# One transfer per tile for rows and ids, five row buffers, and the last batch's stacking issued from POOL

## The chip, the core and the metric

The kernel runs on one core of a Trainium2 chip. A core has five engines with their own instruction queues: PE (TensorE, matmuls), DVE (VectorE), ACT (ScalarE), POOL (GpSimd) and SP (SyncE, here a queue that only issues transfers). Queues wait for each other by semaphores, and each queue runs strictly in its own order, so an instruction that waits holds up everything behind it on its queue. The metric is device time in microseconds (us) of one execution; lower is better.

## The reference, cut to what matters

Two transformer layers on x, 4 batches of 256 tokens, 256 features, all fp32. Each layer adds an attention term and a feed-forward term to x.

```python
x = x + _L0_attn_ref(xn, ...) + _L0_ffn_ref(xn, ...)      # xn = layernorm(x)
x = x + _L1_attn_ref(xn, ...) + _L1_ffn_ref(xn, ...)      # xn = layernorm(x)

def _L1_ffn_ref(x, gate_kernel, wi_0, wi_1, wo):          # 8 experts, the best 2 of each token
    gate_logits = jnp.einsum('bsd,de->bse', x, gate_kernel)
    top_k_weights, top_k_indices = jax.lax.top_k(gate_logits, 2)
    ...
    h = jax.nn.silu(h0) * h1 * combine_w[..., None]
    out = jnp.einsum('bsem,emd->bsd', h, wo)
```

The attention of the second layer is a linear attention by chunks of 128 tokens, for 16 heads of 16 features: scores of q and k times a decay table, plus a carried state.

## The kernel before, in words

**Stages.** For each batch b the first layer runs; beside batch b of the first layer runs batch b-1 of the second layer's attention (`two_layers`). That leaves the second layer's attention of the last batch (b = 3) and the whole expert stage for the end. The two run together there: the expert stage is a loop over tiles, and pieces of the last batch's attention stand at fixed places in it.

**The expert stage.** A token is computed only by its two experts. `scatter(b)` on POOL copies each normalized token row with its id to two places of the DRAM area `xs_scratch`, which is sorted by expert; a row there is 256 values and one id (ROW = 257). After the last batch DVE works out a list of TILES = 23 tiles of 128 rows: `row_at` (where a tile's rows begin) and `expert_at` (which expert's weights). Then for each tile k:

- SP, `tile_in(k)`: the rows into buffer `xs[k % XS]`, XS = 4, and by a second transfer of 4 bytes per partition the ids into column k of `back`. Both add to the semaphore `xs_in{k % XS}`, so PE waits for both. A buffer is free when PE has transposed tile k - XS (`xt_ps`). The start row is read from `row_at` into a register (`value_load`, a TENSOR_LOAD and two register operations) ahead of the transfer: the first XS at once, ahead of any transfer, each later one just ahead of its own.
- PE, round k of its loop: `tile_hidden(k)` (L839, four matmuls, two of them 512 columns), then the transpose back of tile k-1 (L848), `tile_out(k-2)` (L857), and `tile_turn(k+2)`, the transpose of the rows of tile k+2 (L830). ACT and DVE work on the results between (L1148 and L1547 on the hidden values, L1551 copies the turned ones; ACT's copy of the output of tile k is `y_sb`).
- POOL, `tile_scatter(k)` (L424): when `y_sb` of tile k is there, an indirect transfer writes its rows to `ys_scratch` at the ids in `back[:, k]`.

At the end SP waits for all of these, reads `ys_scratch` back, DVE adds, and SP stores.

**The stacking.** To keep fp32 accuracy with bf16 matmuls, q and k are split into three bf16 parts, `qk_sp[:, s]`, s = 0, 1, 2, and copied on the chip to six places each of `k_hat1` and `q_hat1`: 12 transfers of 128 KB for a batch, in three pieces: six when part 0 is there (semaphore `qt_hi`, by ACT), four for part 1 (`qk1_step`, by DVE's L1449), two for part 2 (`qk1_sp`, by DVE's L1452). Piece s is `stacked1(it, s)`, on SP (L295). For the last batch the three pieces stand between `tile_in(4)` and `tile_in(5)`, between `tile_in(5)` and `tile_in(6)`, and between `tile_in(6)` and `tile_in(7)`.

**The last batch's attention in PE's rounds.** `b_turn_qk` in round 0, `b_state` in round 2 (L758), `b_inter` in round 5 (L765), the first `b_score` (L778) in round 6 just behind `tile_hidden(6)`; it waits for all 12 stacking transfers. DVE's `b_parts` pieces stand in its rounds 2, 3 and 4, and `b_state` in round 5.

Names that share memory show under one name in the profile: `arena` holds the four row buffers and the attention's tiles, `q_hat` the tile stage's `y_sb`, `g_sb` and others, `k_hat` and `arena` the transposed rows.

Of the kernel before, what the change touches and what calls it, by code (L numbers as in the profile page):

```python
# [65 lines left out]
KEPT = 4 * EW  # L66
XS = 4
FILLS = 9
# [16 lines left out]
def build(nc, A, out):  # L85
    with ExitStack() as ctx:
# [77 lines left out]
        def part(at, n=512):  # L164
            return arena[:, at:at + n]
# [32 lines left out]
        half = q_hat[:].rearrange("p h t -> p (h t)").bitcast(F32)  # L198
        xs = [part(2 * NJ * ROW + D * i, D) for i in range(XS)]
        xs_t = [part(2 * NJ * ROW + D * XS, D), k_hat[:].rearrange("p g t -> p (g t)").bitcast(F32)]  # L200
        s_sb, g_sb, g_t, y_sb = ([half[:, D * (2 * k + i):D * (2 * k + i + 1)] for i in range(2)] for k in range(4))
# [67 lines left out]
        def _(sp):  # L269
# [91 lines left out]
            def tile_in(k, at):  # L361

                if k >= XS:
                    sp.wait_ge(S["xt_ps"], k - XS + 1)
                sp.dma_start(xs[k % XS], xs_dram[bass.ds(at, P), 0:D]).then_inc(S[f"xs_in{k % XS}"], 16)
                sp.dma_start(back[:, k:k + 1].bitcast(F32), xs_dram[bass.ds(at, P), D:ROW], allow_slow_non_contiguous=True).then_inc(S[f"xs_in{k % XS}"], 16)

# [4 lines left out]
            for k in range(TILES):  # L372
                tile_in(k, first_rows[k] if k < XS else tile_rows(k))
                if XS <= k < XS + 3:
                    stacked1(B, k - XS)
            for i in range(2):
# [11 lines left out]
        def _(pool):  # L388
            pool.memset(padding[:, 0:D], 0.0).then_inc(S["padding"], 1)
            pool.iota(padding[:, D:ROW].bitcast(I32), [[1, 1]], base=2 * NTOK, channel_multiplier=1).then_inc(S["padding"], 1)  # L390
            pool.iota(own[:], [[2 * T, B], [1, 2 * NJ]], base=0, channel_multiplier=2 * NJ).then_inc(S["own"], 1)
            for dst, name in ((bv_b, "bv"), (br_b, "br")):
# [15 lines left out]
            def scatter(b):  # L408

                pool.wait_ge(S["xn1"], b + 1)  # L410
                pool.wait_ge(S["own"], 1)
                pool.tensor_copy(kept[b][:, :, 1, 0:D], kept[b][:, :, 0, 0:D]).then_inc(S["kept"], 1)
                pool.tensor_copy(kept[b][:, :, :, D].bitcast(I32), own[:, 2 * b * NJ:2 * (b + 1) * NJ].rearrange("p (j i) -> p j i", j=NJ)).then_inc(S["kept"], 1)
                pool.wait_ge(S["kept"], 2 * (b + 1))
                pool.wait_ge(S["at_row"], b + 1)
                for j in range(NJ):
                    for i in range(2):
                        pool.indirect_dma_start(xs_dram, bass.IndirectOffsetOnAxis(ap=at_row[:, 2 * (b * NJ + j) + i:2 * (b * NJ + j) + i + 1], axis=0),
                                                kept[b][:, j, i, :], None).then_inc(S[f"scattered{b % 2}"], 16)

            def tile_scatter(k):

                pool.wait_ge(S["y_sb"], k + 1)
                pool.indirect_dma_start(ys_dram, bass.IndirectOffsetOnAxis(ap=back[:, k:k + 1], axis=0), y_sb[k % 2], None, bounds_check=2 * NTOK - 1, oob_is_err=False).then_inc(S[f"y_out{k % 2}"], 16)  # L424
# [28 lines left out]
            for name in SOON:  # L453
                pool.dma_start(consts[name][:], A["c_" + name]).then_inc(S["c1_in"], 16)
            pool.wait_ge(S["w_hi"], 3)
# [22 lines left out]
            for b in range(1, B):  # L478
# [6 lines left out]
                scatter(b - 1)  # L485
            scatter(B - 1)
            for k in range(TILES):
                tile_scatter(k)


        @block.tensor
        def _(pe):
# [64 lines left out]
            def a_mask(b, first=False):  # L557

                if first:
                    pe.wait_ge(S["c1_in"], 16 * len(SOON))  # L560
                    pe.wait_ge(S["ones"], 3)
# [206 lines left out]
            def b_score(b, n):  # L768

                j, four = divmod(n, 4)  # L770
                if n == 0:
                    pe.wait_ge(S["q1_in"], (b + 1) * QK_IN)
                    pe.wait_ge(S["k1_in"], (b + 1) * QK_IN)
# [50 lines left out]
            def tile_turn(k):  # L824

                pe.wait_ge(S[f"xs_in{k % XS}"], 32 * (k // XS + 1))
                if k >= 1:
# [389 lines left out]
        def _(dve):  # L1217
# [298 lines left out]
            def tile_counts():  # L1516

                q = S["counts_step"]
                dve.wait_ge(S["counted"], 1)
# [6 lines left out]
            def tile_lists():  # L1526

                q = S["lists_step"]
                dve.wait_ge(S["listed"], 1)
# [3 lines left out]
                ts(left, each, -float(P), float(NTOK), ALU.mult, ALU.add).then_inc(q, 1)  # L1533
                dve.wait_ge(q, 1)
                dve.tensor_reduce(sums[:, 0, :], before, AX.X, ALU.add)
                tt(rest, before, left.unsqueeze(1).to_broadcast([1, TILES, E]), ALU.mult).then_inc(q, 1)
                dve.wait_ge(q, 2)
                dve.tensor_reduce(sums[:, 1, :], rest, AX.X, ALU.add).then_inc(q, 1)
                dve.wait_ge(q, 3)
                ts(expert_at[:, 0:TILES], sums[:, 0, :], float(E - 1), float(EW), ALU.min, ALU.mult)  # L1540
# [97 lines left out]
            dve.wait_ge(S["c0_in"], 16 * (len(EARLY) - 1))  # L1638
            dve.wait_ge(S["b_in"], 16 * 2)
            a_rope(0, True)  # L1640
# [232 lines left out]
```

## Time and profile before

| | us |
|---|---|
| three runs | 414.26, 413.91, 410.44 |
| their median | 413.91 |
| the profiled execution | 411.19 |
| its span, first to last instruction | 409.4 |
| PE busy in it | 333.3 (81%) |
| DVE / ACT / POOL busy | 257.1 / 149.7 / 108.7 |

The span has three parts: two_layers and what leads to it until about 275 us, the last batch's routing until 292 us, and the tile loop from 294 to 392 us; the rest reads back, adds and stores. How to read the views: a row of a timeline is start, duration, engine, line, operation, tiles and in brackets the idle time of that engine just before it with what ended it; rows of one line that follow each other are merged (x3). L226 is line 226 of the kernel before. "PEclk" is the granted TensorE clock as a share of 2.4 GHz. SPq is SP's queue issuing.

### The profile page before, as it was taken

Reading aid. Unit: us, or ns where it says so; the run is one execution under the profiler, and the core shown is the slowest. Engines: PE = TensorE matmul, PEld = TensorE weight load, DVE = VectorE, ACT = ScalarE, POOL = GpSimd, SP = SyncE. Lnnn points to the kernel's source line nnn. Section 1 sums busy time; section 2 is a strip of 40 time slices with the busy share of each in tenths; the row PEclk is TensorE's granted clock in tenths of the full one; section 3 lists DMA queues with packets and bytes.
Section 4 is the critical chain, followed back from the end, with each engine's and each line's share of the span. In section 5 each row is a group of like instructions: output and inputs, shape, how many; then the busy total and the mean of one; then the engine's idle time right before and its main releaser. Section 6 shows DMA issues by size and latency. Waiting matters only on the chain.

```text
span 409.4 us, 6534 instructions
## 1 busy us (share of the span) xinstructions
PE 333.3 (81%) x2256; PEld 234.7 (57%) x2256; DVE 257.1 (63%) x691; ACT 149.7 (37%) x270; POOL 108.7 (27%) x122
## 2 busy tenths in 40 slices
PE   1854888779999989988989988988786799989920
PEld 0832563668773768873677872477552455656510
DVE  4688736378878797888787881678721344362316
ACT  2611337335356323546424345503141223333300
POOL 3574430017312015504011713002110111222220
PEclk9985999899999999999999998999998899999975
DMA  7970029699772300065300057070229321221025
GB/s 247 374 225 4 0 85 292 173 301 279 242 107 62 85 2 0 2 110 98 76 14 2 2 78 128 2 303 32 77 48 147 86 76 53 73 65 39 28 105 203
DMA packets 39936, 44.25 MB, mean 108 GB/s; under 512 B 8157, under 2 KB 36783, under 8 KB 39776
## 3 DMA queue, kind: packets, MB, share of 16 engines
q1 hardware_dynamic: 36592, 37.74, 36.1%
q0 software_dynamic: 2624, 5.96, 4.6%
q8 instruction: 19, 0.31, 0.3%
q10 hardware_dynamic: 688, 0.13, 0.3%
q14 instruction: 13, 0.11, 0.1%
HBM read 19.19 MB, written 15.64 MB: 85 GB/s over the span
## 4 chain that ended last, share of the span: by engine, by line
PE 52%; DVE 25%; DMA 9%; issue 5%; ACT 4%; SPq 4%; ACTq 1%; DVEq 0%; POOLq 0%
PE bank L226 17%; PE bank L839 10%; DVE nm L1372 4%; PE bank L857 4%; PE bank L792 3%; SPq L295 3%; PE bank L671 3%; DMA q_hat<-qk_sp 2%; PE bank L620 2%; PE bank L660 2%; PE bank L505 2%; DMA back<-xs_scratch 2%; DMA arena<-ys_scratch 2%; PE bank L778 2%; PE bank L499 2%
## 5 line engine op out<-in xcount | busy, mean ns | idle before, releaser
L450 POOL TENSOR_TENSOR h_lo<-arena,h_hi 128x512 fp32r<-128x512 f32 x16 | 20.5, 1281 | 115.9 <-ACT h_hi L1021 115.8
L1372 DVE TENSOR_REDUCE nm<-bank 128x2 f32<-128x512 f32 x64 | 40.6, 683 | 11.1 <-PE bank L620 10.9
L424 POOL DMA_INDIRECT ys_scratch<-q_hat,back x23 | 22.8, 990 | 82.9 <-ACT q_hat L1021 80.0
L226 PE MATMUL bank<-t_hi,w_hi 128*128 128x256 f32 x120 | 39.2, 327 | 6.7 <-ACT ex L1035 2.7
L1547 DVE TENSOR_TENSOR q_hat<-bank,q_hat 128x256 f32<-128x256 f32 x23 | 9.7, 424 | 54.8 <-ACT q_hat L1148 54.8
L1021 ACT ACTIVATE arena<-bank 128x512 f32<-128x512 f32 (+2 forms) x48 | 24.2, 506 | 33.1 <-PE bank L792 12.2
L226 PE MATMUL bank<-t_lo,w_hi 128*128 128x256 f32 x120 | 34.8, 290 | 0.0
L226 PE MATMUL bank<-t_hi,w_lo 128*128 128x256 f32 x120 | 34.4, 287 | 0.0
L1574 DVE TENSOR_TENSOR arena<-bank,c_decay 128x512 f32<-128x512 f32 x32 | 21.7, 688 | 15.4 <-PE bank L778 15.4
L226 PE MATMUL bank<-w_hi,h_hi 128*128 128x256 f32 x96 | 29.9, 311 | 0.8 <-DVE h_lo L1302 0.4
L499 PE MATMUL bank<-w_hi 128*128 128x512 f32 x112 | 30.4, 406 | 0.0
L226 PEld LDWEIGHTS bank<-t_hi,w_hi 128*128 128x128 f32 x120 | 24.0, 200 | 9.2 <-ACT ex L1035 3.6
L620 PE MATMUL bank<-k_hat,q_hat 96*128 96x256 bf16 x128 | 22.1, 284 | 8.0 <-DVE nm L1372 7.3
L226 PE MATMUL bank<-w_lo,h_hi 128*128 128x256 f32 x96 | 27.9, 291 | 0.0
L226 PE MATMUL bank<-w_hi,h_lo 128*128 128x256 f32 x96 | 27.8, 289 | 0.0
L660 PE MATMUL bank<-q_hat,k_hat 98*128 98x512 bf16 x64 | 23.3, 398 | 4.8 <-ACT ex L1058 2.2
L839 PE MATMUL bank<-ex,arena 128*128 x48 | 26.1, 671 | 1.3 <-ACT k_hat L1021 1.3
L1058 ACT ACTIVATE ex<-bank 128x512 f32<-128x512 f32 x36 | 20.3, 595 | 17.6 <-PE bank L660 17.4
L857 PE MATMUL bank<-ex,q_hat 128*128 x92 | 24.1, 385 | 0.8 <-ACT q_hat L1021 0.7
L226 PE MATMUL bank<-w_hi,t_hi 128*128 128x256 f32 (+2 forms) x80 | 22.5, 282 | 1.8 <-DVE t_lo L1302 1.8
L226 PEld LDWEIGHTS bank<-t_lo,w_hi 128*128 128x128 f32 x120 | 23.9, 199 | 0.3
L226 PEld LDWEIGHTS bank<-t_hi,w_lo 128*128 128x128 f32 x120 | 23.8, 198 | 0.0
(226 smaller groups left out, 797.2 us busy)
## 6 DMA issues: line engine op xcount, KB each, us to landing
xs_scratch<-q_hat SPq DMA_DIRECT2D x9, 1028.0 KB, 12.9
q_hat<-qk_sp SPq DMA_DIRECT2D x48, 128.0 KB, 3.6
ex<-in_experts SPq DMA_DIRECT2D x8, 768.0 KB, 10.9
k_hat<-qk_sp SPq DMA_DIRECT2D x24, 128.0 KB, 3.6
arena<-xs_scratch SPq DMA_DIRECT2D x23, 128.0 KB, 2.0
ex<-in_w SPq DMA_DIRECT2D x2, 1024.0 KB, 7.4
arena<-ys_scratch SPq DMA_DIRECT2D x4, 512.0 KB, 5.9
c_decay<-in_c_decay POOLq DMA_DIRECT2D x1, 1024.0 KB, 7.0
```

The source lines that it names most:

```text
L226: ins = pe.matmul(dst, lhs[a], rhs[b], start=first and i == 0, stop=last and i == 2, skip_group_check=True)
L424: pool.indirect_dma_start(ys_dram, bass.IndirectOffsetOnAxis(ap=back[:, k:k + 1], axis=0), y_sb[k % 2], None, bounds_check=2 * NTOK - 1, o ...
L450: pool.tensor_tensor(out=h_lo[:, i % 2, :], in0=hm[i % 2], in1=h_hi[:, i % 2, :].bitcast(F32), op=ALU.subtract).then_inc(S["h_lo"], 1)
L499: pe.matmul(dst[:, :], w_hi[:, 0:P], w_hi[:, 0:512], start=True, stop=True)
L620: last = pe.matmul(bank[3 * (h % 2)][:, j * T:(j + 1) * T], q_hat[0:KS, slot(h), j * P:(j + 1) * P], k_hat[0:KS, h // HPG, :], start=True, ...
L660: pe.matmul(bank[3 * (n % 2)][:, :], k_hat[0:KM, g, kt * P:(kt + 1) * P], q_hat[0:KM].rearrange("p (h g) t -> p h g t", g=G)[:, 2 * quarte ...
L839: last = pe.matmul(made[k % 2][:, :], xs_t[k % 2][:, c * P:(c + 1) * P], ex[:, bass.ds(at + 2 * c * D, 2 * D)], start=c == 0, stop=c == NC ...
L857: last = pe.matmul(bank[4][:, 0:D], g_t[k % 2][:, c * P:(c + 1) * P], ex[:, bass.ds(at + (4 + c) * D, D)], start=c == 0, stop=c == NC - 1)
L1021: act.activation(dst, src, cp).then_inc(S[done], 1)
L1058: act.activation(ring[n % 7], bank[3 * (n % 2)][:], ACT.Exp, scale=1.0 / HD).then_inc(S["probs"], 1)
L1372: dve.tensor_reduce(nm[:, :, slot(h):slot(h) + 1], bank[3 * (h % 2)][:].rearrange("p (j t) -> p j t", j=NJ), AX.X, ALU.max).then_inc(S["ma ...
L1574: tt(ring1[n % 3].rearrange("p (h t) -> p h t", h=4), bank[5 + n % 2][:].rearrange("p (h t) -> p h t", h=4), consts["decay"][:, four * 4:( ...
```

## The change

- XS becomes 5, a row buffer is 257 wide, and `tile_in(k)` is one transfer of 257 values per row. The row buffers and the first of the two transposed-row tiles had shared `arena`; that tile moves into `narrow`.
- POOL gets `tile_back(k)`: it waits for tile k's rows and copies the id column into `back[:, k]`. `tile_back` runs two tiles ahead of `tile_scatter`. SP's transfer into a used buffer now waits for this copy too (semaphore `back`).
- The last batch's three stacking pieces leave SP. POOL issues them as `last_stacked(0)`, `(1)`, `(2)` behind `tile_scatter(0)`, `(1)`, `(2)`, on one semaphore `last_in`, for which the first `b_score` of the last batch waits.
- Semaphores are merged to make room: `own` into `padding`, `c1_in` into `b_in` (so DVE's first `a_rope` also waits for two small constants that POOL loads), `counts_step` and `lists_step` into `tiles_step`.

```diff
-XS = 4
+XS = 5
...
-        xs = [part(2 * NJ * ROW + D * i, D) for i in range(XS)]
-        xs_t = [part(2 * NJ * ROW + D * XS, D), k_hat[:].rearrange("p g t -> p (g t)").bitcast(F32)]
+        xs = [part(2 * NJ * ROW + ROW * i, ROW) for i in range(XS)]
+        xs_t = [narrow[:, D:2 * D], k_hat[:].rearrange("p g t -> p (g t)").bitcast(F32)]
...
                 if k >= XS:
                     sp.wait_ge(S["xt_ps"], k - XS + 1)
-                sp.dma_start(xs[k % XS], xs_dram[bass.ds(at, P), 0:D]).then_inc(S[f"xs_in{k % XS}"], 16)
-                sp.dma_start(back[:, k:k + 1].bitcast(F32), xs_dram[bass.ds(at, P), D:ROW], allow_slow_non_contiguous=True).then_inc(S[f"xs_in{k % XS}"], 16)
+                    sp.wait_ge(S["back"], k - XS + 1)
+                sp.dma_start(xs[k % XS], xs_dram[bass.ds(at, P), :]).then_inc(S[f"xs_in{k % XS}"], 16)
...
                 tile_in(k, first_rows[k] if k < XS else tile_rows(k))
-                if XS <= k < XS + 3:
-                    stacked1(B, k - XS)
...
+            def tile_back(k):
+
+                pool.wait_ge(S[f"xs_in{k % XS}"], 16 * (k // XS + 1))
+                pool.tensor_copy(back[:, k:k + 1], xs[k % XS][:, D:ROW].bitcast(I32)).then_inc(S["back"], 1)
+
             def tile_scatter(k):
 
+                pool.wait_ge(S["back"], k + 1)
                 pool.wait_ge(S["y_sb"], k + 1)
...
+            def last_stacked(s):
+
+                name, count = (("qt_hi", 2), ("qk1_step", 2), ("qk1_sp", 1))[s]
+                pool.wait_ge(S[name], B * count)
+                if s == 0:
+                    pool.wait_ge(S["s1_ps"], (B - 1) * 8)
+                for hat, parts, src in ((k_hat1, K_PARTS, qk_sp[:, s, 2 * T:4 * T]), (q_hat1, Q_PARTS, qk_sp[:, s, 0:2 * T])):
+                    for i in range(NPART):
+                        if parts[i] == s:
+                            pool.dma_start(hat[i * HD:(i + 1) * HD].rearrange("d (h c) t -> d h (c t)", h=HPG), src).then_inc(S["last_in"], 16)
+
+            tile_back(0)
+            tile_back(1)
             for k in range(TILES):
+                if k + 2 < TILES:
+                    tile_back(k + 2)
                 tile_scatter(k)
+                if k < 3:
+                    last_stacked(k)
...
-                if n == 0:
+                if n == 0 and b == B - 1:
+                    pe.wait_ge(S["last_in"], 2 * QK_IN)
+                elif n == 0:
                     pe.wait_ge(S["q1_in"], (b + 1) * QK_IN)
                     pe.wait_ge(S["k1_in"], (b + 1) * QK_IN)
...
-                pe.wait_ge(S[f"xs_in{k % XS}"], 32 * (k // XS + 1))
+                pe.wait_ge(S[f"xs_in{k % XS}"], 16 * (k // XS + 1))
...
-            dve.wait_ge(S["b_in"], 16 * 2)
+            dve.wait_ge(S["b_in"], 16 * (2 + len(SOON)))
             a_rope(0, True)
```

What stands on SP's queue from tile 4 to tile 6, before. TENSOR_LOAD and the ISA rows at L359 are the register load of a tile's start row, L365 its rows, L366 its ids, L295 the stacking; `arena` is the row buffer:

```order
L365 DMA arena<-xs_scratch 128x256
L366 ISA
L366 DMA back<-xs_scratch 128x1
L295 DMA k_hat<-qk_sp 16x8x512 [waits s1_ps,qt_hi]
L295 DMA k_hat<-qk_sp 16x8x512 x2
L295 DMA q_hat<-qk_sp 16x8x512 x3
L359 TENSOR_LOAD row_at
L359 ISA x2
L365 ISA [waits xt_ps]
L365 DMA arena<-xs_scratch 128x256
L366 ISA
L366 DMA back<-xs_scratch 128x1
```

The same place in the changed kernel, where L366 is the one transfer of a tile:

```order
L366 DMA arena<-xs_scratch 128x257
L359 TENSOR_LOAD row_at
L359 ISA x2
L366 ISA [waits back,xt_ps]
L366 DMA arena<-xs_scratch 128x257
L359 TENSOR_LOAD row_at
L359 ISA x2
L366 ISA [waits back,xt_ps]
L366 DMA arena<-xs_scratch 128x257
```

Nothing stands between the tiles' transfers any more, and each waits for PE's transpose and POOL's id copy of the tile that had the buffer.

POOL's queue before, from the last batch's scatter to its end:

```order
L418 DMA xs_scratch<-arena,at_row 9216x257 [waits at_row,kept]
L418 DMA xs_scratch<-arena,at_row 9216x257 x3
L424 DMA ys_scratch<-q_hat,back 2176x256 [waits y_sb] x23
L86 UNCONDITIONAL_BRANCH
```

POOL's queue now, from the id copy of tile 2 (L422) over the first two scatters (L428) and stacking pieces (L500):

```order
L422 COPY back<-arena 128x1 [waits xs_in2]
L428 DMA ys_scratch<-q_hat,back 2176x256 [waits y_sb,back]
L500 DMA k_hat<-qk_sp 16x8x512 [waits s1_ps,qt_hi]
L500 DMA k_hat<-qk_sp 16x8x512 x2
L500 DMA q_hat<-qk_sp 16x8x512 x3
L422 COPY back<-arena 128x1 [waits xs_in3]
L428 DMA ys_scratch<-q_hat,back 2176x256 [waits y_sb,back]
L500 DMA k_hat<-qk_sp 16x8x512 [waits qk1_step]
L500 DMA k_hat<-qk_sp 16x8x512
L500 DMA q_hat<-qk_sp 16x8x512 x2
```

The 12 stacking transfers stand between POOL's first three scatters and behind them, and the id copies between those.

## Rows read from the trace of the kernel before

**Rows 1.** Chain that ended last, in order of time: start us, us, what.

```profile
291.02 0.26 SPq L359
291.79 0.36 SPq L365
...
309.27 3.91 DMA back<-xs_scratch
...
314.27 3.34 PE bank L839 x4
...
322.17 1.98 DMA back<-xs_scratch
...
325.08 3.61 PE bank L839 x4
```

**Rows 2.** Timeline of SP's queue, from the first stacking piece on.

```profile
304.04 1.86 SPq L295 DMA_DIRECT2D k_hat<-qk_sp  x3
305.95 1.90 SPq L295 DMA_DIRECT2D q_hat<-qk_sp  x3
308.74 0.34 SPq L365 DMA_DIRECT2D arena<-xs_scratch  x1
...
320.23 0.60 SPq L295 DMA_DIRECT2D q_hat<-qk_sp  x1
321.64 0.34 SPq L365 DMA_DIRECT2D arena<-xs_scratch  x1
```

**Rows 3.** Timeline of PE: two waits for rows, and round 6.

```profile
308.91 1.03 PE L857 MATMUL bank<-ex,q_hat 128*128 x4
313.22 0.44 PE L830 MATMUL bank<-c_ident_f,arena 128*128 128x128 f32 x2 [3.28 <-DMA back<-xs_scratch]
...
324.20 0.44 PE L830 MATMUL bank<-c_ident_f,arena 128*128 128x128 f32 x2 [2.15 <-DMA back<-xs_scratch]
324.47 0.61 PE L765 MATMUL bank<-arena 128*128 128x128 f32 x4
...
328.52 0.39 PE L778 MATMUL bank<-q_hat,k_hat 96*128 96x128 bf16 x4
...
330.28 1.94 PE L839 MATMUL bank<-ex,k_hat 128*128 x4
```

**Rows 4.** Stretches: length, PE, PEld, DVE, ACT, POOL busy, PEclk, DMA share, GB/s.

```profile
90.84:93.00 2.16, 2.16 (x18) 2.02 (x19) 1.88 (x4) 1.65 (x2) 0.96 (x1) 1.00 1.12 298
314.50:318.00 3.50, 3.50 (x7) 1.58 (x7) 0.00 (x0) 0.37 (x1) 0.00 (x0) 0.54 0.45 58
325.00:327.00 2.00, 2.00 (x4) 0.92 (x4) 0.00 (x0) 0.44 (x2) 0.00 (x0) 0.50 0.49 132
376.43:379.45 3.02, 3.02 (x13) 1.86 (x13) 1.35 (x5) 1.04 (x4) 0.98 (x1) 1.00 0.01 1
```

**Rows 5.** Timeline of PE: the start of the stretch at 90.84.

```profile
90.84 0.35 PE L226 MATMUL bank<-w_hi,t_hi 128*128 128x256 f32 x1 [1.50 <-DVE t_lo L1302]
```

**Rows 6.** Timeline of POOL: a plain transfer, a copy, indirect transfers, scatter 0.

```profile
15.57 0.54 POOL L460 DMA_DIRECT2D c_cos<-in_c_cos  x1
...
276.08 0.19 POOL L413 COPY arena<-own 128x4 int32<-128x4 int32 x1
...
284.51 0.97 POOL L418 DMA_INDIRECT xs_scratch<-arena,at_row  x1 [0.30 <-issue]
...
305.67 1.09 POOL L424 DMA_INDIRECT ys_scratch<-q_hat,back  x1 [17.33 <-ACT q_hat L1021]
```

**Rows 7.** SP's stacking transfers to `k_hat`, 303 to 322 us: issue to landing.

```profile
DMA to landing us min/median/max: 3.2/3.5/4.0
```

**Rows 8.** Timelines of DVE and ACT: `a_rope`, ACT's output copy of tile 0, part 2.

```profile
17.29 0.48 DVE L1324 SCALAR_TENSOR_TENSOR ex<-bank,c_bqk,ex 128x256 f32<-128x256 f32 x1 [0.79 <-PE bank L226]
...
304.48 0.38 ACT L1021 ACTIVATE q_hat<-bank 128x256 f32<-128x256 f32 x1 [0.18 <-PE bank L857]
...
318.39 1.22 DVE L1452 TENSOR_TENSOR qk_sp<-arena,qk_sp 128x1024 bf16<-128x1024 f32 x1
```

More of the change, by code:

```diff
@@ L390, in _ @@
             pool.iota(padding[:, D:ROW].bitcast(I32), [[1, 1]], base=2 * NTOK, channel_multiplier=1).then_inc(S["padding"], 1)
-            pool.iota(own[:], [[2 * T, B], [1, 2 * NJ]], base=0, channel_multiplier=2 * NJ).then_inc(S["own"], 1)
+            pool.iota(own[:], [[2 * T, B], [1, 2 * NJ]], base=0, channel_multiplier=2 * NJ).then_inc(S["padding"], 1)
             for dst, name in ((bv_b, "bv"), (br_b, "br")):
@@ L410, in scatter @@
                 pool.wait_ge(S["xn1"], b + 1)
-                pool.wait_ge(S["own"], 1)
+                pool.wait_ge(S["padding"], 3)
                 pool.tensor_copy(kept[b][:, :, 1, 0:D], kept[b][:, :, 0, 0:D]).then_inc(S["kept"], 1)
@@ L453, in _ @@
             for name in SOON:
-                pool.dma_start(consts[name][:], A["c_" + name]).then_inc(S["c1_in"], 16)
+                pool.dma_start(consts[name][:], A["c_" + name]).then_inc(S["b_in"], 16)
             pool.wait_ge(S["w_hi"], 3)
@@ L559, in a_mask @@
                 if first:
-                    pe.wait_ge(S["c1_in"], 16 * len(SOON))
+                    pe.wait_ge(S["b_in"], 16 * (2 + len(SOON)))
                     pe.wait_ge(S["ones"], 3)
@@ L1516, in tile_counts @@
             def tile_counts():
-                q = S["counts_step"]
+                q = S["tiles_step"]
                 dve.wait_ge(S["counted"], 1)
@@ L1526, in tile_lists @@
             def tile_lists():
-                q = S["lists_step"]
+                q = S["tiles_step"]
                 dve.wait_ge(S["listed"], 1)
@@ L1533, in tile_lists @@
                 ts(left, each, -float(P), float(NTOK), ALU.mult, ALU.add).then_inc(q, 1)
-                dve.wait_ge(q, 1)
+                dve.wait_ge(q, 3)
                 dve.tensor_reduce(sums[:, 0, :], before, AX.X, ALU.add)
                 tt(rest, before, left.unsqueeze(1).to_broadcast([1, TILES, E]), ALU.mult).then_inc(q, 1)
-                dve.wait_ge(q, 2)
+                dve.wait_ge(q, 4)
                 dve.tensor_reduce(sums[:, 1, :], rest, AX.X, ALU.add).then_inc(q, 1)
-                dve.wait_ge(q, 3)
+                dve.wait_ge(q, 5)
                 ts(expert_at[:, 0:TILES], sums[:, 0, :], float(E - 1), float(EW), ALU.min, ALU.mult)
```

## The prediction

> **What bounds the kernel now.** I read the 40 slices of the page first: PE is at 8 or 9 tenths almost everywhere, except for one dip in the second half and the tail. Then the chain that ended last, in order of time. In the tile loop it is nearly all PE, but between 304 and 325 us it leaves PE twice for a transfer of a tile's ids, and in front of each stands SP's stacking [rows 1]. The timeline of PE shows these as its two longest waits of the second half: 3.28 us before 313.22 and 2.15 us before 324.20, both at L830, the transpose of a new tile's rows (tiles 5 and 7) [rows 3]. SP's queue shows why: it can't send for tile 5 until it has waited for q and k's first part (304.04) and issued six transfers; tile 5's rows go out only at 308.74, and those of tile 7 only at 321.64, behind two transfers (the second at 320.23) that waited for DVE's last part, L1452, done at 319.61 [rows 2, 8]. The buffers had long been free. So the stall is head-of-line blocking on SP, and it costs a second time: after each wait the granted clock is 0.54 (314.5 to 318) and 0.50 (325 to 327), that is the 1.2 GHz level, where an undisturbed round has 1.00 [rows 4]. The four matmuls of `tile_hidden` take 3.34 and 3.61 us there instead of the 1.94 of round 7 [rows 1, 3].
>
> **One transfer per tile.** It removes 23 id transfers. The chain names them as what PE waited for, but only because they are issued behind the rows, 0.5 us later. In the steady loop nobody waits for them, so that is worth nothing there. At the start the saving is spent: SP reads the fourth start row at 291.02, 0.26 us for the load and about as much for its register operations, and only then issues the first rows, at 291.79 [rows 1]. With five buffers it reads five first, so the first rows leave some 0.5 us later, and the missing id transfer gives about the same back. I count 0. Nothing hides it; its error is a few tenths.
>
> **The two stalls go.** SP now sends for tiles 5, 6 and 7 as soon as the transposes of tiles 0, 1 and 2 and the id copies are done, before 304. Round 3: its L857 group begins at 308.91 and takes 1.03, and the transpose adds little [rows 3], so round 4 starts at 310.1 and not at 314.27 [rows 1]: 4.2 us. Round 4 at full clock is 3.02 us, the length of the last stretch, which is exactly one steady round [rows 4]: round 5 starts at 313.1. Round 5 is 3.02 plus L765, about 0.6 [rows 3]: round 6 starts at 316.7. Its `tile_hidden` ends at 318.6, and from the first L778 to the next L839 it was 330.28 - 328.52 = 1.76 [rows 3], so without any new wait round 7 starts at 320.4 instead of 330.28. **Gross gain 9.9 us.** From there on PE is busy without a gap at full clock in both kernels, with the same instructions, and the gain is carried to the end.
>
> **The new wait.** L778 in round 6 needs all 12 stacking transfers. Before, it had slack: the last was issued at 320.23, landed some 3.5 later [rows 2, 7], and was needed at 328.52. Now PE wants them at 318.6 and POOL's queue decides. POOL must first do scatter 0, which starts at 305.67, 0.8 after ACT's `y_sb` at 304.86, and takes 1.09 [rows 6, 8]: stacking starts at 306.8, 2.8 us later than SP's 304.04. Let c be the cost of one stacking issue on POOL. Behind the six come an id copy and scatter 1 (0.19, again 0.8 to its start, 1.0: 2.0 us), four issues, 2.0 us again, two issues. The last issue starts at 306.8 + 4.0 + 11c = 310.8 + 11c; with a landing of 3.2 [rows 7] all have landed at 314.0 + 11c. PE waits 11c - 4.6. The data are there in time: DVE's last part, L1452, ended 2.0 us after the `tile_hidden` of round 4 (314.27 + 3.34 = 317.61, and 319.61) [rows 1, 8], so it comes near 314, ahead of POOL's last piece for any c of 0.5 or more.
>
> What is c? No POOL row has this shape. A plain POOL transfer takes 0.54 [rows 6]; SP issues three stacking transfers in 1.91 us, 0.64 each [rows 2]; the upper bound is POOL's indirect form, 0.97 in itself and 1.27 with the idle time ahead of it [rows 6]. The form is plain, so I take 0.60, between the first two: **a wait of 2.0 us**. A wait of 1.50 was followed by full clock, one of 2.15 by 0.50 [rows 3, 4, 5]; 2.0 lies between. I take full clock, and keep for the range what half clock cost in round 6: 330.28 - 325.08 = 5.2 us against 1.9 + 1.76, so 1.6.
>
> What else queues behind POOL: id copies hold back SP's transfers for tiles 8 and 9. With c = 0.60 the copy of tile 3 is done near 311, tile 8's rows are needed near 319; hidden. Copies cost 0.2 on an engine that is mostly idle.
>
> The Trainium skill, "DMA: Bandwidth & Descriptors", section "Issuing engines are not separate DMA queues", says that issuing from several engines only saves the sequencer's time to start a transfer, usually small beside the transfer. By that rule the 12 issues at 0.64, 7.7 us of SP's queue, would be most of what can be won, and the traffic stays. The rows disagree: what is saved is mostly SP's waits for the parts, which held up tiles whose buffers were free. Where they agree is traffic: tile 5's ids took 3.91 behind six stacking transfers, tile 7's 1.98 [rows 1]. In the new order tile 5's rows are in before the stacking starts.
>
> The same page gives about 1 us to the first byte from GpSimd and 0.6 us from sync (section "Specifications"). By that the landing would be 0.4 us later and the wait 2.4 instead of 2.0. No row here compares the two in a quiet stretch, and the sum above doesn't use it.
>
> **The merged semaphores.** DVE's first `a_rope` now waits for two constants too, which POOL issues ahead of those of 15.57 us; it starts at 17.29 behind PE [rows 6, 8]. Nothing; if they were late, the first layer would start late by as much.
>
> **Sum.** 0 at the start, -9.9 from the stalls and clock, +2.0 for the wait: -7.9 us. The profiled execution takes 411.19, so 403.3. That execution is below the median of the runs (413.91) and above the lowest (410.44); the mean of all four is 412.45. I apply the difference to that mean: **404.5 us**.
>
> **Rivals.**
> 1. *Longer wait, and the clock falls after it.* c from 0.62 to 0.8: a wait of 2.2 to 4.2, plus 1.6 for half clock in what follows. The gain is 6.1 to 4.1; 406.4 to 408.4. For it: SP needs 0.64 for the stacking form and 0.34 of issue for a tile's rows [rows 2], so the form has a price, and POOL has not issued it before. Against: nothing but the 0.54 of the flat form.
> 2. *POOL issues at the duration of its indirect form*, c = 0.98: a wait of 6.2, gain 9.9 - 6.2 - 1.6 = 2.1; 410.4.
> 3. *The other side: the stacking is later than before.* At the indirect form with its idle time, c = 1.27, the wait is 9.4 and the sum 9.9 - 9.4 - 1.6 = -1.1: 413.6. It loses from c = 1.17 on, and by over 1% from c = 1.55 on. The mechanism is the one moved queue: PE stands at L778, and POOL's own scatters 1 and 2 are late behind the stacking.
> 4. *The change doesn't do what it says*: PE still waits at L830 for tiles 5 or 7, because id copies on POOL hold buffers. The buffer of tile 5 needs only the copy of tile 0, so against. It would leave 3 to 5 us of the 9.9.
>
> **How the numbers follow.** Forecast (short wait, full clock) 0.50, its own range 401 to 407; rival 1 0.22; rival 2 0.10; rival 3 0.08; rival 4 0.05; 0.05 for what I don't see. A measurement here tells about 1% (4.1 us) from no change. Faster by over 1%: the forecast, most of rival 1 and half of rival 4, and some of the rest: 0.77. Within 1%: rival 2, part of rivals 1, 3 and 4: 0.17. Slower: c above 1.5, or a wait that I don't see: 0.06. Range: the low end is the lowest run less the gross gain, 410.44 - 9.9 = 400.5; the high end takes in rival 2, 411.
>
> **What would show it.** Right: L830 in rounds 3 and 5 without waits; L839 of round 4 at about 1.9 us and PEclk 1.00 from 306 to 318; SP's transfers for tiles 5 to 7 issued before 304; POOL's 12 stacking rows in groups of 6, 4 and 2 with 0.5 to 0.65 each; a wait of 1 to 3 us at the first L778. Wrong: stacking rows of 1 us, a wait there over 4 us, PEclk 0.5 behind it, or first rows issued later than 292.5. A difference before 275 us would be something that I have no term for.

## The result, and the profile after

The changed kernel takes **410.14 us** (median of 20 runs, 407.41 to 412.08), the kernel before 413.01 (20 runs, 410.1 to 415.77). The ratio is 0.9932, with a 95% interval of 0.9906 to 0.9958: faster by 2.9 us, where the prediction had 7.9 and 404.5 us. The difference is clear of the noise but below 1% (4.1 us), a case to which the prediction gave a chance of 0.17. The time lies inside the range given (400.5 to 411), at its slow end. One execution of e8 below, at 415.74 us, was in a slower state, and its median and ratio leave it out.

| | before | after |
|---|---|---|
| median, us | 413.01 | 410.14 |
| profiled execution, us | 411.19 | 409.41 |
| its span, us | 409.4 | 407.6 |
| hidden(3) to hidden(7), us | 23.41 | 19.05 |
| hidden(7) to the end, us | 79.1 | 78.2 |

hidden(k) stands here and below for the first matmul of `tile_hidden(k)`. In the before profile hidden(3) is at 306.87:

```profile
306.87 1.98 PE L839 MATMUL bank<-ex,k_hat 128*128 x4 [0.38 <-issue]
```

The stretch between hidden(3) and hidden(7) holds all that the change moves around the stacking; it needs no common zero of time, which matters since the profiled executions reach the tile loop at different times (below). Behind hidden(7) the two don't differ by more than chance: a second profile of before has 78.0 us there.

The timeline of PE in the changed kernel (start, us, line, operation, tiles, and in brackets the wait ahead with what ended it); L862 is `tile_hidden`, L853 the transpose of a new tile's rows, L801 the first `b_score`, L786 `b_inter`:

```profile
298.46 3.20 PE L862 MATMUL bank<-ex,narrow 128*128 x4 [0.71 <-ACT k_hat L1044]
...
310.37 1.98 PE L862 MATMUL bank<-ex,k_hat 128*128 x4
...
313.27 0.38 PE L853 MATMUL bank<-c_ident_f,arena 128*128 128x128 f32 x2
313.49 1.88 PE L862 MATMUL bank<-ex,narrow 128*128 x4
...
316.51 1.88 PE L862 MATMUL bank<-ex,k_hat 128*128 x4
...
319.51 0.38 PE L853 MATMUL bank<-c_ident_f,arena 128*128 128x128 f32 x2
319.73 0.70 PE L786 MATMUL bank<-arena 128*128 128x128 f32 x4
320.79 1.98 PE L862 MATMUL bank<-ex,narrow 128*128 x4 [0.36 <-ACT k_hat L1044]
326.18 0.46 PE L801 MATMUL bank<-q_hat,k_hat 96*128 96x128 bf16 x4 [3.41 <-DMA q_hat<-qk_sp]
...
329.42 2.12 PE L862 MATMUL bank<-ex,k_hat 128*128 x4
```

Both waits of [rows 3] are gone: the L853 rows of 313.27 and 319.51 have no bracket. Round 4 has the length of an undisturbed round (313.49 to 316.51, 3.02 us), and the four matmuls of `tile_hidden` take 1.88 us in rounds 4 and 5. In their place stands one wait, 3.41 us ahead of the first score, and it ends with a stacking transfer, `q_hat<-qk_sp`. The chain that ended last shows what led to it:

```profile
309.47 1.02 POOL ys_scratch L428
310.49 1.66 POOL k_hat L500 x3
312.15 1.75 POOL q_hat L500 x3
...
313.94 0.21 POOL back L422
...
314.70 1.05 POOL ys_scratch L428
315.76 1.09 POOL k_hat L500 x2
...
318.26 1.06 POOL ys_scratch L428
319.32 0.56 POOL k_hat L500
319.88 6.25 DMA q_hat<-qk_sp
...
326.18 0.46 PE bank L801 x4
```

POOL issues three stacking transfers in 1.66 us, 0.55 each; scatters 1 and 2 and id copies stand between the pieces. The last transfer is issued at 319.88 and takes 6.25 us to land. All twelve, from 303 to 326 us (issue to landing, minimum, median, maximum):

```profile
DMA to landing us min/median/max: 3.1/5.1/6.3
```

Before it was 3.2/3.5/4.0 [rows 7], but that holds only for the six `k_hat` transfers, which lead each piece: for the `q_hat` transfers of that trace the profile gives no landing. The one trace with the stacking on SP that has all twelve is that of e6 (below), where they are spread over 12 us. Its answer for SP's L295:

```profile
DMA to landing us min/median/max: 3.2/3.9/5.2
```

Within the first piece the two engines are alike: 3.1 to 5.3 us from POOL here, 3.2 to 5.2 from SP in e6. They part behind it, where the last transfer lands in 3.32 us in e6 and in 6.25 here. The stretches (length, PE, PEld, DVE, ACT, POOL busy, PEclk, DMA share, GB/s) show the cause and the second cost:

```profile
310.50:326.20 15.70, 11.93 (x45) 6.66 (x46) 5.25 (x12) 3.89 (x11) 10.60 (x19) 1.00 0.98 162
...
326.00:330.00 4.00, 3.82 (x17) 3.13 (x18) 1.36 (x3) 0.75 (x2) 0.00 (x0) 0.57 0.09 28
```

From the first stacking issue until PE goes on, 15.7 us, the DMA engines are at a mean share of 0.98: 0.46 in the first 1.5 us, then 0.87 to 1.16 in each 2 us. Behind the wait the granted clock is 0.57, the 1.2 GHz level for most of it, and from the first score to hidden(7) it takes 3.24 us (326.18 to 329.42) where before it took 1.76 (328.52 to 330.28, [rows 3]).

### The profile page after: what moved, and what is told of

It is laid out like the page before. It is cut to its first block, busy times and chain, and to the rows that moved or that the text cites. A ratio compares the mean times of both kernels' runs of the same rounds, so it can differ in the third digit from the quotient of the medians.

```text
span 407.6 us, 6528 instructions
## 1 busy us (share of the span) xinstructions
PE 336.2 (82%) x2256; PEld 237.8 (58%) x2256; DVE 257.1 (63%) x691; ACT 149.5 (37%) x270; POOL 120.0 (29%) x157
## 4 chain that ended last, share of the span: by engine, by line
PE 53%; DVE 24%; DMA 8%; issue 5%; ACT 4%; POOL 2%; SPq 2%; ACTq 1%; POOLq 0%; DVEq 0%
PE bank L226 18%; PE bank L862 9%; PE bank L880 4%; DMA q_hat<-qk_sp 4%; DVE nm L1395 4%; PE bank L641 3%; PE bank L815 3%; PE bank L692 3%; PE bank L520 2%; PE bank L681 2%; PE bank L526 2%; PE bank L801 2%; DVE rs L1261 2%; SPq L295 1%; PE bank L871 1%
## 5 line engine op out<-in xcount | busy, mean ns | idle before, releaser
L428 POOL DMA_INDIRECT ys_scratch<-q_hat,back x23 | 22.9, 997 | 62.3 <-ACT q_hat L1044 56.8
L226 PE MATMUL bank<-w_hi,h_hi 128*128 128x256 f32 x96 | 30.8, 321 | 0.8 <-DVE h_lo L1325 0.4
L520 PE MATMUL bank<-w_hi 128*128 128x512 f32 x112 | 31.3, 416 | 0.0
L641 PE MATMUL bank<-k_hat,q_hat 96*128 96x256 bf16 x128 | 23.2, 295 | 7.6 <-DVE nm L1395 6.3
L1044 ACT ACTIVATE arena<-bank 128x512 f32<-128x512 f32 (+2 forms) x36 | 19.8, 549 | 26.1 <-PE bank L815 12.2
L862 PE MATMUL bank<-ex,narrow 128*128 x48 | 24.2, 628 | 1.1 <-ACT k_hat L1044 1.1
```

Source lines behind the costliest of these rows:

```text
L226: ins = pe.matmul(dst, lhs[a], rhs[b], start=first and i == 0, stop=last and i == 2, skip_group_check=True)
L520: pe.matmul(dst[:, :], w_hi[:, 0:P], w_hi[:, 0:512], start=True, stop=True)
L641: last = pe.matmul(bank[3 * (h % 2)][:, j * T:(j + 1) * T], q_hat[0:KS, slot(h), j * P:(j + 1) * P], k_hat[0:KS, h // HPG, :], start=True, ...
L862: last = pe.matmul(made[k % 2][:, :], xs_t[k % 2][:, c * P:(c + 1) * P], ex[:, bass.ds(at + 2 * c * D, 2 * D)], start=c == 0, stop=c == NC ...
L1044: act.activation(dst, src, cp).then_inc(S[done], 1)
```

## The experiments

All kernels start from the changed one. In the table "loop" is hidden(3) to hidden(7) of the profiled execution; e4 and e5 leave transfers out, so what they compute for the last batch is not of use. The medians are of three to six executions.

| | edit | median us | ratio to before | loop us | wait at the first score |
|---|---|---|---|---|---|
| before | | 413.01 | | 23.41 | 0 |
| after | | 410.14 | 0.9932 [0.9906, 0.9958] | 19.05 | 3.41 |
| e1 | stacking on SP again | 405.03 | 0.9804 [0.9762, 0.9845] | 14.88 | 0 |
| e2 | only the stacking moved | 409.38 | 0.9909 [0.9872, 0.9947] | 19.66 | 4.05 |
| e3 | piece 0 ahead of scatter 0 | 408.24 | 0.9873 [0.9823, 0.9922] | 17.03 | 1.89 |
| e4 | no stacking of the last batch | 401.85 | 0.9743 [0.9682, 0.9804] | 13.78 | 0 |
| e5 | without piece 1 | 407.26 (one run) | | 14.32 | 0.1 |
| e6 | on SP, behind tiles 7, 8, 9 | 402.95 | 0.9769 [0.9723, 0.9814] | 14.18 | 0.23 |
| e7 | e6 with four start rows first | 404.48 | 0.979 [0.9738, 0.9841] | 14.07 | 0 |
| e8 | PE kept busy ahead of the wait | 408.63 | 0.9899 [0.9838, 0.996] | 17.48 | hidden in filling |

### What the wait costs in all: the last batch's stacking left out

```diff
                 tile_scatter(k)
-                if k < 3:
-                    last_stacked(k)
...
-                if n == 0 and b == B - 1:
-                    pe.wait_ge(S["last_in"], 2 * QK_IN)
-                elif n == 0:
+                if n == 0 and b < B - 1:
```

> The changed kernel without the last batch's 12 stacking transfers and without PE's wait for them (its scores of that batch are of the batch before). Theory A: it takes away the whole new wait of 3.41 us and the half clock behind it, about 1.6 us: 5 us below the changed kernel, ratio 0.981; round 7 starts 23.0 to 23.5 us after round 2 instead of 24.3. Rival (the loss against the prediction lies elsewhere, in the start of the loop): under 2 us, ratio 0.989 or more.

The timeline of PE without the stacking, from hidden(3) to hidden(7) (L858; L797 is the first score):

```profile
307.05 1.98 PE L858 MATMUL bank<-ex,k_hat 128*128 x4
...
317.25 1.98 PE L858 MATMUL bank<-ex,narrow 128*128 x4
319.07 0.39 PE L797 MATMUL bank<-q_hat,k_hat 96*128 96x128 bf16 x4
...
320.83 1.94 PE L858 MATMUL bank<-ex,k_hat 128*128 x4
```

The loop part takes 13.78 us. So the two stalls and their half clock were worth 23.41 - 13.78 = 9.6 us, and the moved stacking costs 19.05 - 13.78 = 5.3 us of it. No placement of the stacking can be expected to have a shorter loop part than 13.78. The ratio, 0.9743, came out lower than expected: the interval, 0.9682 to 0.9804, just leaves out 0.981. The median is 8.3 us below the changed kernel, of which the loop part explains 5.3. The other 3 us stay open; the four executions go from 400.37 to 405.85, and the profiled one, at 400.86, reached hidden(3) at 307.05, the changed kernel at 310.37 (below).

### Whose work is it: stacking on SP again, or the stacking's move alone

e1 keeps the five buffers and the one transfer and gives the stacking back to SP, by the same line as before. With XS = 5 that is behind tiles 5, 6 and 7, where it was behind tiles 4, 5 and 6. e2 has only the move to POOL, with XS = 4, two transfers a tile and no id copies.

```diff
                 tile_in(k, first_rows[k] if k < XS else tile_rows(k))
+                if XS <= k < XS + 3:
+                    stacked1(B, k - XS)
...
-                if k < 3:
-                    last_stacked(k)
...
```

> The changed kernel with the last batch's 12 stacking transfers given back to SP, behind the rows of tiles 5, 6 and 7; one transfer per tile, five buffers and the id copies stay. Theory A (in the changed kernel the 12 transfers are issued in one block from 310.5 to 320.4 us, the DMA engines are full, and the last ones land 6.25 us after their issue instead of 3.2): on SP the first six start 2 to 3 us earlier and the three pieces have gaps between them, so the last land 3 to 4 us after issue and PE waits under 1 us at the first L778 of the last batch; time 3 to 5 us below the changed kernel, ratio to before 0.980 to 0.986. Theory B (SP's order is itself the harm, whatever stands behind the stacking): PE again waits at the transposes of new tiles and the ratio is 0.995 or more.

```diff
-XS = 5
+XS = 4
...
-                sp.dma_start(xs[k % XS], xs_dram[bass.ds(at, P), :]).then_inc(S[f"xs_in{k % XS}"], 16)
+                sp.dma_start(xs[k % XS], xs_dram[bass.ds(at, P), 0:D]).then_inc(S[f"xs_in{k % XS}"], 16)
+                sp.dma_start(back[:, k:k + 1].bitcast(F32), xs_dram[bass.ds(at, P), D:ROW], allow_slow_non_contiguous=True).then_inc(S[f"xs_in{k % XS}"], 16)
...
```

> Only the move of the stacking to POOL: four buffers and two transfers per tile as before. Both theories on the wait say that it is the same as in the changed kernel, 3 to 4 us at the first L778. If one transfer per tile and the fifth buffer are worth nothing, as predicted, the ratio is that of the changed kernel, 0.993 within 0.003. If they bring something, it is 0.997 or more; if they cost something at the start, where five start rows are read instead of four, it is 0.990 or less.

e2 is the changed kernel again: its loop part is 19.66 us, its ratio 0.9909 against 0.9932, within both intervals, and its timeline of PE has the same wait on the same transfer:

```profile
326.49 0.61 PE L796 MATMUL bank<-q_hat,k_hat 96*128 96x128 bf16 x4 [4.05 <-DMA q_hat<-qk_sp]
```

So the move to POOL alone gives the change's whole result. e1 is 5 us better than the changed kernel (4.2 in the loop part) although the same transfers stand in front of tiles' rows on SP: one tile more is sent ahead of each piece, and the stall shrinks to two short waits. How much of this the fifth buffer gives and how much the one transfer per tile, no run separates. Its timeline of PE:

```profile
317.37 1.98 PE L860 MATMUL bank<-ex,k_hat 128*128 x4 [0.72 <-ACT narrow L1042]
...
320.67 0.44 PE L851 MATMUL bank<-c_ident_f,arena 128*128 128x128 f32 x2 [0.24 <-DMA arena<-xs_scratch]
...
325.10 1.94 PE L860 MATMUL bank<-ex,k_hat 128*128 x4
```

and the `k_hat` transfers of its stacking (line L295, 303 to 326 us; again no landing of a `q_hat` transfer is given) land as they did before:

```profile
DMA to landing us min/median/max: 3.2/3.6/4.0
```

The part of the change that the prediction had counted at nothing is thus worth more than the part that it had counted at 7.9 us, once the stacking stays on SP.

### Why the last transfer takes 6.25 us: less traffic in the block, or an earlier start

e5 leaves out the four transfers of piece 1 and keeps POOL's queue else as it is. e3 puts piece 0 ahead of scatter 0, so that it starts about when SP would have started it; pieces 1 and 2 stay behind scatters 1 and 2.

```diff
-                if k < 3:
+                if k in (0, 2):
                     last_stacked(k)
...
-                    pe.wait_ge(S["last_in"], 2 * QK_IN)
+                    pe.wait_ge(S["last_in"], 16 * 8)
```

> The changed kernel without the four stacking transfers of part 1 of the last batch. Theory A (full DMA engines make the last transfers late): a third of the 1.5 MB is missing, and the landing of the last two falls from 6.25 us to 3.5 to 4.5 us; no wait at the first L778 or under 1 us. Rival (POOL's plain transfers land late by themselves): the landing of the last two stays at 6 us, also of the first six.

```diff
+                if k == 0:
+                    last_stacked(0)
                 tile_scatter(k)
-                if k < 3:
+                if 1 <= k < 3:
                     last_stacked(k)
```

> The changed kernel with POOL's first stacking piece ahead of the scatter of tile 0 instead of behind it. Its source is ready about 2.8 us before tile_hidden(3), and POOL began it 0.1 us after that. Theory A (the block of 12 fills the DMA engines, and its start sets when the last lands): the block starts 2.5 us earlier, the last two land 1.5 to 2.5 us earlier, PE's wait falls from 3.4 to 1 to 2 us and is then short enough to be followed by full clock; 3 to 4 us below the changed kernel, ratio to before 0.983 to 0.988. Rival (the last piece is late because of its own source or of POOL's scatters of tiles 1 and 2): the wait stays above 3 us, ratio 0.991 or more.

The last transfer in e5's chain:

```profile
321.03 3.49 DMA q_hat<-qk_sp
```

The same transfer, issued by the same engine 9.0 us after hidden(3) (9.5 in the changed kernel), lands in 3.49 instead of 6.25 us, with 0.5 of the 1.5 MB gone from ahead of it. It lands 0.05 us behind the moment when PE is ready, so PE waits only 0.1 us. It isn't the issuing engine and not the form of the transfer: it is the work in front of it. Is that work queued on POOL's own queue or in the DMA engines that both queues use? SP's transfers answer it. From 303 to 330 us a tile's rows took this long to land (count, size, median in us), first in the changed kernel, then in e6:

```profile
arena<-xs_scratch SPq DMA_DIRECT2D x4, 128.5 KB, 5.3
arena<-xs_scratch SPq DMA_DIRECT2D x6, 128.5 KB, 2.1
```

SP issues nothing else in the changed kernel in that stretch, and its transfers are late too, 4.4 to 5.8 us against at most 4.0 in e6. So the delay is not on POOL's queue alone: the DMA engines that both queues share are full. e3 says the same from the other side. POOL's timeline and then PE's:

```profile
309.12 1.66 POOL L500 DMA_DIRECT2D k_hat<-qk_sp  x3 [8.65 <-ACT qk_sp L1046]
310.78 1.57 POOL L500 DMA_DIRECT2D q_hat<-qk_sp  x3
...
320.43 0.57 POOL L500 DMA_DIRECT2D k_hat<-qk_sp  x1
320.99 0.53 POOL L500 DMA_DIRECT2D q_hat<-qk_sp  x1
```

```profile
311.45 1.98 PE L864 MATMUL bank<-ex,k_hat 128*128 x4
...
325.76 0.40 PE L803 MATMUL bank<-q_hat,k_hat 96*128 96x128 bf16 x4 [1.89 <-DMA q_hat<-qk_sp]
...
328.48 2.66 PE L864 MATMUL bank<-ex,k_hat 128*128 x4
```

Piece 0 starts 2.3 us before hidden(3) (309.12 against 311.45) and not 0.1 behind it. The last issue is no earlier than in the changed kernel (9.5 us after hidden(3) in both), yet it lands in 4.72 us (325.71 - 320.99), and the wait is 1.89, both as expected. The expectation was wrong on the clock and by it on the time. It had full clock behind a wait of 1 to 2 us, but the granted clock is 0.64 from the first score to hidden(7) and 0.73 in hidden(7), which takes 2.66 us. So the loop part is 2.0 us shorter than in the changed kernel and the median 1.9, not 3 to 4.

### The second cost, the clock: PE kept busy ahead of the wait

```diff
                 if n == 0 and b == B - 1:
+                    fill(bank[6], 14)
                     pe.wait_ge(S["last_in"], 2 * QK_IN)
```

`fill` issues matmuls into a bank that nobody reads.

> The changed kernel with 14 idle matmuls of 512 columns (3.1 us) ahead of PE's wait at the first L778 of the last batch (L801 in the changed kernel). They compute nothing that is used. If the half clock behind the wait costs 1.5 us: the first score still starts when the stacking has landed, the granted clock stays 1.00, the next tile_hidden follows 1.8 us behind the first score instead of 3.2, and the time falls by 1.5 us, ratio 0.989. Rival (the clock is not bound to this idle time): no change.

The chain and the timeline of PE:

```profile
320.88 6.15 DMA q_hat<-qk_sp
```

```profile
327.08 0.40 PE L802 MATMUL bank<-q_hat,k_hat 96*128 96x128 bf16 x4
...
328.85 1.94 PE L863 MATMUL bank<-ex,k_hat 128*128 x4
```

The transfer is as late as before (6.15), the scores begin when it lands, the granted clock is 1.00 from 326 to 330 us, and now first score to hidden(7) is 1.77 us and not 3.24. So of the 5.3 us the clock is 1.5. The medians, 408.63 against 410.14, agree with it in sign and size; the intervals of the two ratios overlap.

### A better place

If SP has sent tiles 5 to 7 ahead (which five buffers allow), the stacking can stand behind tiles 7, 8 and 9 on SP and start when the parts are there. e7 also reads only four start rows ahead of the first transfer.

```diff
                 tile_in(k, first_rows[k] if k < XS else tile_rows(k))
+                if XS + 2 <= k < XS + 5:
+                    stacked1(B, k - XS - 2)
...
```

> The stacking on SP behind the rows of tiles 7, 8 and 9 instead of 5, 6 and 7 (five buffers, one transfer per tile, id copies on POOL). Theory A: the rows of tiles 6 and 7 are in before the stacking begins, so the waits of 0.72 and 0.24 us in rounds 5 and 6 of the kernel with the stacking behind tiles 5 to 7 go; from tile_hidden(3) to tile_hidden(7) it takes 13.8 to 14.3 us (14.88 there, 13.78 with no stacking at all); ratio 0.974 to 0.980. Rival (the copies on POOL or the traffic hold tiles 8 and 9): waits at the transposes of tiles 8 and 9, ratio 0.981 or more.

> The same as the kernel with the stacking behind tiles 7, 8 and 9, with four start rows read ahead of the first transfer instead of five. From the first read of a start row to tile_hidden(0) it took 7.4 us with five; it should take 6.9 to 7.1. In the time that is 0.1%, below what can be measured: ratio within 0.003 of the kernel beside it.

SP's timeline in e6:

```profile
303.97 1.86 SPq L295 DMA_DIRECT2D k_hat<-qk_sp  x3
305.87 1.89 SPq L295 DMA_DIRECT2D q_hat<-qk_sp  x3
308.89 0.35 SPq L366 DMA_DIRECT2D arena<-xs_scratch  x1
310.30 1.19 SPq L295 DMA_DIRECT2D k_hat<-qk_sp  x2
...
315.87 0.60 SPq L295 DMA_DIRECT2D q_hat<-qk_sp  x1
```

and PE's:

```profile
306.82 1.98 PE L860 MATMUL bank<-ex,k_hat 128*128 x4 [0.40 <-issue]
...
319.23 0.40 PE L799 MATMUL bank<-q_hat,k_hat 96*128 96x128 bf16 x4 [0.23 <-DMA q_hat<-qk_sp]
...
321.00 1.94 PE L860 MATMUL bank<-ex,k_hat 128*128 x4
```

The stacking starts 2.85 us before hidden(3), its last transfer lands 3.32 us after its issue (in the chain), the share of the DMA engines from 303.97 to 319.19 is 0.79, and PE waits 0.23. With 402.95 us, 0.9769 of before, e6 is faster than both kernels, and its loop part is within 0.4 us of that of e4; a second profiled execution (below) took 406.23 beside 414.12 of before. e7 saves 0.5 us at the start in its trace (first start row read to hidden(0) 6.95 instead of 7.49), which its median doesn't show: the two intervals overlap.

### Is there a difference ahead of the tile loop?

In the five profiles with the stacking on POOL the granted clock from 48 to 58 us was 0.66; in four of the five others it was 1.00. The change moves no work in that stretch, so three kernels were profiled once more, unedited, to tell chance from a property of the program.

> The changed kernel once more, unedited. The question is a difference ahead of the tile loop that the prediction had no term for: in the five profiles with the stacking on POOL the granted clock from 48 to 58 us was 0.66, in four of the five without it 1.00 (one 0.83), and the first start row was read at 290.97 to 294.22 us against 288.85 to 292.31. Theory A, by chance of the execution: the clock there is 0.66 or 1.00, whatever it was before. Theory B, tied to the program: 0.66 again, first start row read at 291 to 294. In the loop both expect from hidden(3) to hidden(7) 19.0 us within 0.4 and a wait of 3 to 4 us ahead of the first score.

> The kernel of e6_sp_later once more (stacking on SP behind tiles 7, 8 and 9), unedited. Theory A (chance): clock from 48 to 58 us 0.66 or 1.00. Theory B (tied to the program): 1.00 again, first start row read at 288.5 to 291. In the loop both expect 14.2 us from hidden(3) to hidden(7), and a time of 401 to 406 us.

> The kernel before once more, unedited. Theory A (chance): clock from 48 to 58 us 0.66 or 1.00. Theory B (tied to the program): 1.00 again, first start row read at 288.5 to 290. In the loop both expect 23.4 us from hidden(3) to hidden(7).

The stretch from 48 to 58 us, in the first profile of the kernel before and in its second one:

```profile
48.00:58.00 10.00, 6.96 (x46) 4.85 (x46) 7.12 (x10) 2.55 (x4) 6.39 (x7) 1.00 0.01 2
```

```profile
48.00:58.00 10.00, 8.03 (x32) 4.94 (x31) 7.61 (x11) 2.37 (x2) 7.55 (x7) 0.66 0.00 0
```

The same program shows 1.00 once and 0.66 the next time, and so does e6. So the program alone doesn't set it. That the move to POOL has no part in it is not shown: all six profiles with the stacking on POOL have 0.66, four of the seven others 1.00, and the second profiles were taken on another chip than those of e1 to e8. What speaks for chance is the mean clock of the single executions: it goes from 0.936 to 0.949 in the 20 of the changed kernel, whose profile has 0.942, and from 0.943 to 0.958 in the six of e6. In the second profile of before SP sends the first rows at 294.04 instead of 291.79, and its time is 414.46 against 411.19. In the loop all three repeat themselves: the changed kernel 19.13 us with a wait of 3.39 (landing 6.23), e6 14.18, before 23.94. Half clock in hidden(0), which the first profile of after shows (298.46, 3.20 us), appears in all three, before too, and so doesn't belong to the change either.

## Why the prediction was right or wrong, step by step

- **What bounds the kernel; the two stalls and their half clock, 9.9 us.** Right: 9.6 by e4. SP's waits did hold up tiles whose buffers were free; L853 no longer waits, and tiles 5 to 7 are sent ahead. Round 5 is longer than the 3.6 us counted (316.51 to 320.79 is 4.28; 4.06 in e4): the next `tile_hidden` waits 0.36 for ACT, L786 takes 0.70 and not 0.6, and the groups ahead of it 0.2 more than in round 4. Without a wait at the score the prediction had 13.5 us from hidden(3) to hidden(7) (306.87 to 320.4), e4 has 13.78.
- **The start, 0.** Right: first start row read to first rows sent is 3.25 us against 2.69, and to hidden(0) 7.49 against 7.31. The first rows went out at 294.22, later than the 292.5 that the prediction named as a sign of being wrong, but the second profile of before has 294.04, so an absolute time is no such sign.
- **The price of a stacking issue on POOL, 0.60.** Right, a little high: 0.55. Rivals 2 and 3, which needed 0.98 and 1.27, fell away with it.
- **When POOL starts and ends issuing.** Right for the start: the first issue is 0.1 us behind hidden(3), worked out as 0.1 ahead (306.8 against 306.87). The last is 9.5 us behind it, 10.5 by the prediction: 1.0 too late, half of it from the price.
- **The landing, "with a landing of 3.2 [rows 7]".** This is the step that failed. It took the least of a group of rows from a kernel whose three pieces were issued over 17 us, with rests of the DMA engines between them, and used it for one whose twelve transfers follow each other within 10 us. The group also holds only the `k_hat` transfers, and the one that PE waits for last is a `q_hat` transfer. Step by step: last issue 9.5 us behind hidden(3), landing 6.25, needed 12.4 behind it (320.79 + 1.98 - 310.37): a wait of 3.4. With 3.2 it would have been 0.3. The other errors (issue 1.0 early, need 0.7 late) worked for the kernel; this one cost 3.05 us. The three together make the wait 1.4 us longer than the 2.0 predicted.
- **"I take full clock" behind the wait.** Wrong, mostly as a result of the longer wait: behind 3.41 us of idle came half clock and 1.5 us more, which the prediction had kept for the range with 1.6. At the wait of 2.0 that it forecast, full clock would have been a poor choice too: e3's 1.89 us were followed by partly half clock.
- **The sum.** Predicted: 9.9 - 2.0 = 7.9. In the traces: 9.6 - 5.3 - 0.2 = 4.1 us, the 5.3 being the wait of 3.4, 1.5 of clock and 0.4 in small waits and longer groups of rounds 5 and 6. In the medians: 2.9, at most 3.9 by the interval. So the gross gain was 0.3 too high, the start 0.2 too low, the wait 1.4 too short, and the clock (1.5) and the longer groups (0.4) were not in the sum. The rest between traces and medians, about 1 us, stays open; executions of one kernel differ by more than that ahead of the loop.
- **The rivals.** Rival 1, a longer wait and half clock behind it, is what happened, in size and in its two parts, but not from the cause that it named: POOL's price was 0.55, below the 0.62 from which it was to begin. It gave 406.4 to 408.4, and the median of 410.14 lies above that, next to the 410.4 of rival 2, whose cause (a price of 0.98) is not what happened.
- **Queues and traffic.** The prediction weighed what the Trainium skill says in "DMA: Bandwidth & Descriptors", section "Issuing engines are not separate DMA queues", and kept from it only that the traffic stays. The rest of the rule is that transfers share the same 16 engines and interleave with each other, whoever issues them. The trace agrees, with 6.25 us for the last transfer, where the first of the block took 3.1 and the same last one 3.49 in e5, and with 5.3 us for SP's own transfers beside the block. What I had noted as "tile 5's ids took 3.91 behind six stacking transfers" [rows 1] was this very effect, read only for tiles and not for the stacking itself.

Why does the same traffic fit on SP? Two estimates, both from the lengths between the first stacking issue and the last landing. By length times share of the DMA engines the work is 13.0 us before (304.04 to 323.80, 0.66), 13.0 in e1, 12.0 in e6 and 15.3 in after; the last landings of before and e1 are estimated from the `k_hat` transfer ahead. The share is a rough measure, since it differs by a quarter between e6 and after (0.79 and 0.98) at nearly the same 158 and 161 GB/s. By the lengths as they are it takes 15.2 us in e6 and 15.6 in after. So from the first issue it takes some 12 to 15 us until the last landing, whoever issues. SP starts 2.8 us before hidden(3), where PE needs the result 12.4 us behind it: there are 15.2 us. POOL, behind scatter 0, starts 0.1 us behind hidden(3): it has 12.3, in which tile rows and scatters also want to pass. By these estimates even POOL issues at no cost would have left little or no room; the prediction asked how fast the issuing is, and it had to ask how long the work of the DMA engines is. That it is this work, and not the number of issues, is what e5 and SP's late transfers show; the estimates themselves were not tested by a run of their own.

## What to carry to other kernels

A landing time read from spaced transfers holds only for spaced transfers: when a change packs them closer, lay bytes and DMA share of the stretch against its length before the issue prices. Look, too, which transfers a landing row counts: here it left out the ones that land last. To cure head-of-line blocking, first look whether the blocked work can be sent earlier on the same queue (one more buffer, the blocking part a few tiles later, e6) before the blocking part goes to another engine, where it stands behind that engine's own waits. And waits of PE like those in the rows below (1.77 to 3.41 us) are to be priced with the lower clock that followed them.

## What the runs showed of the hardware

- Issued on quiet DMA engines, a stacking transfer of 128 KB lands as fast from POOL as from SP: the first of the block in 3.1 us, SP's fastest in 3.2, and the six of a first piece in 3.1 to 5.3 and 3.2 to 5.2 us (e6). The Trainium skill ("DMA: Bandwidth & Descriptors", section "Specifications") gives GpSimd a longer time to the first byte than sync; here no difference is seen.
- In a closely packed block the landing grows within each piece and is higher at its end: 3.1 to 5.3 us in the first six of twelve, 4.7 to 5.8 in the next four, 5.9 and 6.3 in the last two, at a DMA share of 0.98 and 162 GB/s. Spread over 12 us (e6) the last two land in 3.6 and 3.3.
- The granted clock after idle time of PE: 3.41 us idle, then 0.57; 2.15 us, then 0.50 [rows 3, 4]; 1.89 us (e3), then 0.64, and `tile_hidden` at 2.66 us instead of 1.94; 1.77 us (second profile of before), then 0.71, and `tile_hidden` at 3.08; 1.50 us, then 1.00 [rows 4, 5]. So the length of the wait alone doesn't order what follows. With matmuls that nobody needs in place of the idle time the clock stayed at 1.00 (e8).
- Two profiles of the kernel before differ by 2.3 us in when the first rows are sent (291.79 and 294.04), with the clock at 0.66 or 1.00 between 48 and 58 us. Stretches between two instructions inside the loop repeat within 0.1 us in two kernels and 0.5 in the third, and they were what could be compared.
